# The last layer of an eight-core transformer stack: routing and sorting of the first half inside the attention, bias products on 128 rows, eight selector buffers

## The chip, the cores and the metric

The kernel runs as one program on the 8 cores of one Trainium2 chip. Each core holds its own 1,024 of the 8,192 tokens and all the weights; the cores exchange nothing. The metric is the device time in microseconds of the slowest core, one launch. Engines are called PE (TensorE), DVE (VectorE), ACT (ScalarE), POOL (GpSimd) and SP (SyncE, which starts DMAs).

## The reference, cut to what matters

Four pairs of attention and feed-forward (FFN) follow one another, each `x = layernorm(x + f(x))`, on `x` of 32 x 256 x 128 in float32. The change touches the last pair only:

```python
def _L3_attn_ref(x, Wq, bq, Wk, bk, Wv, bv):        # 8 heads of 16
    q, k, v = ((x @ W + b).reshape(b_, n, 8, 16) for W, b in ...)
    scores = jnp.einsum('bngh,bmgh->bnmg', q, k) / sqrt(128)
    probs = softmax(scores, axis=-1)                # over the 8 heads
    return jnp.einsum('bnmg,bmgh->bngh', probs, v).reshape(b_, n, 128)

def _L3_ffn_ref(x, Wgate, bgate, W1, b1, W2, b2, Wg, bg, Wl, bl, W3, b3):
    topv, topi = top_k(x @ Wgate + bgate, 2)        # of 8 experts
    combine = softmax(topv) put at topi
    z = (x @ W1[e] + b1[e]) * (x @ W2[e] + b2[e])   # 128 -> 256
    g = z @ Wg[e] + bg[e]                           # 256 -> 256
    o = g * sigmoid(g) * (z @ Wl[e] + bl[e])
    y = o @ W3[e] + b3[e]                           # 256 -> 128
    return sum over e of combine[e] * y
```

## The kernel before, in words

The program is written by hand, engine by engine: each engine has one stream of instructions in the order of the code, and waits on semaphores that others raise. `of()` gives the semaphore and value for the shared ones, `W()` for those counted by step. A core's 1,024 tokens are 8 tiles of 128, worked in two halves, steps 0 and 1 (`STEPS`), of 4 tiles each (`TPI`).

**Attention of the last layer** (`attn3` on each engine). A step handles its half in four groups of queries, u = 0 to 3, whose scores have 128 x 2,048 elements (8 heads of 256 keys). For each u: scores on PE (L1837), maximum over heads and subtraction on DVE (L2487, L2489), exponential on ACT (L1217), sums over heads as matmuls with the identity on PE (L1852), reciprocal on DVE (L2496), and the product of exponential and reciprocal on POOL (L824, L827). The last group's first five heads are multiplied on DVE (L2500, `last_probabilities`), the other three on POOL. Then the context (L1867) and its turning back (L1877), the residual on DVE (L2505), and a layer norm, whose reciprocal root is made on POOL (`inverse_std`, L679 and L681). In step 1 the queues have room: POOL subtracts the float32r upper part of large FFN weights from the weights (`lower_part`, L706; the list is `SPLIT["a3"]`), to keep what rounding took away, and clears the stage for the bias rows (L807). `rest` does two more such subtractions on DVE (L2539).

**FFN of the last layer** (`ffn3`, POOL `experts3`). Each half's 512 tokens go to two experts each, 1,024 rows, and are sorted by expert into 15 slots of 128 rows (`NS`; `SLOTS` is 30 for both halves), each slot with one expert. For a half, in this order:

1. `turn_x` on PE (L1320) transposes the tokens, ACT copies them (`take_xT`), and PE makes the logits of the router (L1913).
2. `route` on DVE (L2342 to L2363) picks the two largest of 8 in 13 small instructions, each waiting for the one before; ACT makes their softmax as a tanh (L1235); `marks` (L2552 to L2554) writes the two weights and the one-hot sum.
3. `ranks` on PE (L1923 to L1926) counts, by 14 matmuls of 8 columns, how many earlier rows went to each expert; `bases`, `places` and `experts` on DVE (L2560 to L2582) turn the counts into each row's place and each slot's expert.
4. `sort` on POOL (L716) scatters each token to its two places in DRAM, by 8 indirect DMAs; `take_slots` on SP (L626) loads the sorted rows back.

Then the slots run through a pipeline: transpose of the slot's rows (`turn_slot`, L1944), first product (`first`, L1955 the bias, L1957 the weights), `z = x1 * x2`, its transpose (`turn_z`, L1966), gate product (`gate`, L1977 the bias, L1981 twelve matmuls), `o`, its transpose (`turn_o`, L1991), down product (`down`, L2001 the bias, L2003). One period of it holds the gate of slot m-1, the down product of slot m-2 and the first product of slot m. A bias is added by a matmul of its own: its left side is a selector (`select` on POOL, L736), which is 1 in the rows of the slot's expert, and its right side `bias_rows`, with the upper part of the biases in rows 0 to 31 and what rounding left in rows 32 to 63. The selector of slot n has one of four buffers, `sel3[0:64, n % 4]`, and waits for the down product of slot n-4. The first half's results are gathered back (`gather`, L726) in slots 19 to 22, and `combine` on DVE (L2611) adds the two weighted results to each token.

In the code before, all of points 1 to 4 of the first half stands at the beginning of `ffn3`, behind the whole attention, only `turn_x` between the two contexts of step 1. The second half's stands inside the slot loop: logits at m = 1, ranks at m = 5, its `sort` from slot 8.

## Time and profile before

| | us |
|---|---|
| median of 3 runs (lowest to highest) | 818.54 (813.78 to 818.95) |
| the profiled execution | 817.36 |
| its span on the slowest core, core 4 | 815.6 |
| spans of all cores | 807.3 to 815.6 |
| mean granted clock of the cores | 0.885 to 0.903 |
| PE busy (share of the span) | 663.6 (81%) |
| PE weight loads | 462.5 (57%) |
| DVE busy | 439.7 (54%) |
| ACT busy | 378.9 (46%) |
| POOL busy | 279.8 (34%) |

The span runs from the first to the last record of a core; 1.8 us of the execution's time lie around it. All rows below are of core 4. A share of busy time is a mean over nine stages (four pairs and the loading), so it tells of no stage by itself.

### The profile page before, as it was taken

The page shows a single profiled execution, that of the slowest core. Times are in us where ns is not written, and L with a number is a line of the kernel's source. Part 1 is how long each engine was busy: PE and PEld are TensorE (multiplying, and loading weights), DVE is VectorE, ACT ScalarE, POOL GpSimd, SP SyncE. Part 2 cuts the span into 40 slices and gives each one's busy share as a digit, 9 for nine tenths or more (in the row PEclk, how much of TensorE's full clock was granted, in tenths as well). Part 3 has the DMA queues.
Part 4 walks back from the last instruction along what each step waited for, and adds up shares of the span by engine and source line. Part 5 has one row for each costly group of instructions (what it writes and reads, how often), then busy time and mean ns, then how long its engine had stood idle before and what let it go on. Part 6 is the DMA issues. An engine that isn't in the chain of part 4 may idle for free.

```text
span 815.6 us, 11299 instructions; the slowest of 8 cores (807.3 to 815.6 us)
## 1 busy us (share of the span) xinstructions
PE 663.6 (81%) x3766; PEld 462.5 (57%) x3766; DVE 439.7 (54%) x895; ACT 378.9 (46%) x703; POOL 279.8 (34%) x255
## 2 busy tenths in 40 slices
PE   5799889997999877689999977777233999999880
PEld 3566557785565335357756744545122777777660
DVE  5877643315787224866666687977640323324222
ACT  3687774533776636345645565634101323333230
POOL 3156631001000034646626622529623014141104
PEclk9999999996898899989999997979655879999795
DMA  2221500000000260000000029000002001210011
GB/s 60 67 83 29 114 1 1 1 1 0 2 2 3 76 151 1 0 2 1 0 1 1 1 90 280 1 0 4 1 6 68 8 10 39 62 37 21 10 30 39
DMA packets 36665, 26.61 MB, mean 33 GB/s; under 512 B 4801, under 2 KB 34802, under 8 KB 36610
## 3 DMA queue, kind: packets, MB, share of 16 engines
q1 hardware_dynamic: 35586, 23.79, 10.7%
q0 software_dynamic: 1024, 2.10, 0.9%
q8 instruction: 33, 0.54, 0.3%
q14 instruction: 22, 0.18, 0.1%
HBM read 20.25 MB, written 5.51 MB: 32 GB/s over the span
## 4 chain that ended last, share of the span: by engine, by line
PE 66%; DVE 14%; POOL 6%; issue 6%; ACT 5%; DMA 2%; SPq 1%; POOLq 0%; DVEq 0%; ACTq 0%
PE banks L1493 10%; PE banks L1981 6%; PE banks L1526 5%; PE banks L1403 4%; PE banks L1773 4%; PE banks L1350 4%; PE banks L1957 4%; PE banks L1362 3%; PE banks L1386 3%; PE banks L2003 2%; PE banks L1955 2%; PE banks L1977 2%; ACT early L910 1%; DVE max L2487 1%; DVE neg_max L2144 1%
## 5 line engine op out<-in xcount | busy, mean ns | idle before, releaser
L2144 DVE TENSOR_REDUCE neg_max<-banks 128x4 f32<-128x1024 f32 x64 | 78.3, 1224 | 31.1 <-PE banks L1362 21.2
L817 POOL TENSOR_TENSOR early<-early 128x512 f32<-128x512 f32 (+1 forms) x48 | 71.4, 1510 | 53.7 <-DVE early L2401 30.8
L1493 PE MATMUL banks<-xTr,early_r 128*128 128x512 f32 (+1 forms) x304 | 81.4, 412 | 6.7 <-DVE early L2401 6.7
L1493 PEld LDWEIGHTS banks<-xTr,early_r 128*128 128x128 f32 (+1 forms) x304 | 55.5, 188 | 26.0 <-DVE early L2401 7.2
L910 ACT ACTIVATE early<-banks 128x1024 f32<-128x1024 f32 x64 | 64.8, 1013 | 5.7 <-PE banks L1386 5.1
L2408 DVE TENSOR_TENSOR early_r<-early,wg_upper 128x512 fp32r<-128x512 f32 (+2 forms) x52 | 43.9, 850 | 35.5 <-ACT wg_upper L1146 35.5
L1350 PE MATMUL banks<-xT,aug 128*128 128x256 f32 x192 | 56.9, 426 | 2.7 <-DVE early L2121 1.5
L736 POOL TENSOR_SCALAR mid_r<-aw 64x128 fp32r<-64x128 f32 x30 | 18.0, 601 | 103.0 <-PE banks L2003 102.8
L1362 PE MATMUL banks<-k_p,q_p 64*128 64x256 f32 (+1 forms) x256 | 35.1, 354 | 12.3 <-DVE neg_max L2144 10.3
L2604 DVE TENSOR_TENSOR mid<-banks,mid 128x256 f32<-128x256 f32 x30 | 12.7, 424 | 56.4 <-ACT mid L1259 54.6
L1350 PEld LDWEIGHTS banks<-xT,aug 128*128 128x128 f32 x192 | 36.6, 210 | 10.1 <-DVE early L2121 2.2
L1526 PE MATMUL banks<-early_r,w_upper 128*128 128x512 f32 x128 | 41.8, 400 | 0.1
L687 POOL TENSOR_TENSOR rstd<-mv,epsc 128x2 f32<-128x2 f32 x8 | 1.7, 214 | 115.1 <-DVE mv L2173 115.1
L1362 PEld LDWEIGHTS banks<-k_p,q_p 64*128 64x128 f32 (+1 forms) x256 | 21.3, 203 | 34.5 <-issue 17.1
L2593 DVE TENSOR_TENSOR mid<-banks,mid 128x256 f32<-128x256 f32 x30 | 12.7, 424 | 51.3 <-ACT mid L1247 43.3
L2401 DVE TENSOR_TENSOR early<-banks,early 128x512 f32<-128x512 f32 (+2 forms) x52 | 35.5, 683 | 5.2 <-PE banks L1493 5.1
L1403 PE MATMUL banks<-early 128*32 128x256 f32 x512 | 38.0, 419 | 0.0
L1386 PE MATMUL banks<-q_p,k_p 64*128 64x256 f32 (+1 forms) x256 | 32.2, 331 | 7.0 <-ACT early L910 5.1
L1981 PE MATMUL banks<-wg_upper,mid_r 128*128 x120 | 37.4, 322 | 0.0
L1137 ACT ACTIVATE early<-banks 128x512 f32<-128x512 f32 (+2 forms) x52 | 31.0, 597 | 13.0 <-PE banks L1493 10.7
L1852 PE MATMUL banks<-mid,ident 128*128 128x256 f32 x128 | 30.9, 396 | 6.4 <-ACT mid L1217 6.4
L1259 ACT ACTIVATE mid<-banks 128x256 f32<-128x256 f32 x30 | 11.5, 384 | 52.2 <-PE banks L1981 50.7
(301 smaller groups left out, 1643.6 us busy)
## 6 DMA issues: line engine op xcount, KB each, us to landing
early<-in_L_ffn_h_wT SPq DMA_DIRECT2D x8, 256.0 KB, 2.8
early<-in_L_ffn_W SPq DMA_DIRECT2D x2, 1024.0 KB, 9.7
early<-in_L_ffn_Wg SPq DMA_DIRECT2D x2, 1024.0 KB, 14.1
early<-in_L_ffn_Wl SPq DMA_DIRECT2D x2, 1024.0 KB, 13.4
sorted<-max SPq DMA_DIRECT2D x2, 960.0 KB, 8.5
aug<-sorted SPq DMA_DIRECT2D x6, 320.0 KB, 3.4
result<-mid SPq DMA_DIRECT2D x30, 64.0 KB
mid<-in_L_ffn_Wg SPq DMA_DIRECT2D x1, 1408.0 KB, 9.4
```

Source lines behind the costliest of these rows:

```text
L817: pool.tensor_tensor(h, h, share2[0:n, j % 2, :], op=ALU.mult).then_inc(s["scaled"], 1)
L910: act.activation(pT[g % 2][:, 4 * pair:4 * pair + 4, :], banks[:, 0:2, :].rearrange("p b (k q) -> p (b k) q", k=2), ACT.Exp, scale=float(H ...
L1350: ins = pe.matmul(bk[:, j_ * S:(j_ + 1) * S], aug[:, j_, col, :], xT[:, o:o + S], start=True, stop=True)
L1362: ins = pe.matmul(bank[2 + m][:, q * S:(q + 1) * S], q_p[rows_, col, o + q * P:o + (q + 1) * P], k_p[rows_, col, o:o + S], start=True, sto ...
L1386: ins = pe.matmul(bank[m][:, half * S:(half + 1) * S], k_p[rows_, col, o + half * P:o + (half + 1) * P], q_p[rows_, col, o:o + S], start=T ...
L1403: ins = pe.matmul(bank[4][32 * hh:32 * hh + 32, 0:S], vh[:, b % 2 * 2 + k, HU * j + hh, :], pT[g % 2][:, 2 * hh + k, :], start=(k == 0), s ...
L1493: ins = pe.matmul(to, w[a], x[:, b, :], start=(k == 0), stop=(k == 2))
L1526: ins = pe.matmul(bank[c][:, :], w[a][:, k, c * P:(c + 1) * P], h[part][:, k, :], start=((part, k, a) == (0, 0, 0)), stop=((part, k) == OR ...
L1981: ins = pe.matmul(bank[2 + n % 2][:, g * I3:(g + 1) * I3], zr3[:, n % 2, a, f * P:(f + 1) * P], w[b][f][:, bass.ds(e, 1), :].rearrange("p ...
L2144: dve.tensor_reduce(neg_max[:, g % 2, :, 2 * pair:2 * pair + 2].rearrange("p q b -> p b q"), banks[:, 2:4, :].rearrange("p b (q n) -> p b ...
L2401: dve.tensor_tensor(h2[(9 * i + j) % 2][0:n, c, :], bank[2 + k % 2][0:n, :], act2[0:n, k % 2, :], ALU.mult)\
L2408: dve.tensor_tensor(h2r[1][b][0:n, c, :], h2[b][0:n, c, :], h2r[0][b][0:n, c, :].bitcast(F32), ALU.subtract)\
```

## The change

It has four parts.

1. **Routing and sort of the first half.** Points 1 to 4 above move into step 1 of the attention: `turn_x` behind the sums of u = 0, the logits behind those of u = 1, the ranks behind those of u = 2; `route` behind the reciprocal of u = 1, `marks` ahead of that of u = 2, `bases`, `places` and `experts` behind `last_probabilities`. The eight DMAs of the sort stand on POOL behind its last product and ahead of `inverse_std` of step 1. Two of the four `lower_part` move to step 0, the other two ahead of step 1's products. The bias copies, and a Silu that loads its table, move on ACT ahead of the attention's last output.
2. **Bias rows and selectors on 128 partitions.** `stage3`, `bias_rows` and `sel3` use all 128 partitions; rows 64 to 127 of stage and bias rows are zero, so that the products are the same.
3. **Eight selector buffers.** `select` of slot n waits for the down product of slot n-8; the first half's `gather` moves from slots 19 to 22 to slots 22 to 25, and its `inverse_std` from slot 25 to 28.
4. **The combine by halves.** `gathered0` and `gathered1` now count pairs of tiles and not halves of the tokens, and `combine` waits for tiles 0 and 1, adds them, and then for tiles 2 and 3.

```diff
-    sel3 = mid_r[:, at_r + 12 * P:at_r + 16 * P].rearrange("p (n c) -> p n c", n=4)
+    sel3 = mid_r[:, at_r + 12 * P:at_r + 20 * P].rearrange("p (n c) -> p n c", n=8)
...
-    stage3 = aug_flat[0:64, 0:BIASES]
+    stage3 = aug_flat[:, 0:BIASES]
-    bias_rows = [xTr[0:64, :, :].rearrange("p a n -> p (a n)"), k3[1][0:64, 0, 0:P]]
+    bias_rows = [xTr[:, :, :].rearrange("p a n -> p (a n)"), k3[1][:, 0, 0:P]]
...
-                                            bass.IndirectOffsetOnAxis(index[:, i, k, t:t + 1], 0)).then_inc(s[f"gathered{i}"], 16)
+                                            bass.IndirectOffsetOnAxis(index[:, i, k, t:t + 1], 0)).then_inc(s[f"gathered{t // 2}"], 16)
...
-                if n >= 4:
-                    pool.wait_ge(*of("y_full", n - 3))
-                pool.tensor_scalar(sel3[0:64, n % 4, :], whose_all[i][0:64, k:k + 1].broadcast_to([64, P]), row_id[0:64, :], None,
+                if n >= 8:
+                    pool.wait_ge(*of("y_full", n - 7))
+                pool.tensor_scalar(sel3[:, n % 8, :], whose_all[i][:, k:k + 1].broadcast_to([P, P]), row_id, None,
                                    ALU.is_equal).then_inc(s["sel"], 1)
...
-            for t in range(TPI):
-                sort(0, t)
             for n in range(SLOTS):
                 if NS > n >= 8 and n - 8 < TPI:
                     sort(1, n - 8)
-                if NS + 4 <= n < NS + 4 + TPI:
-                    gather(0, n - NS - 4)
-                if n == NS + 10:
+                if NS + 7 <= n < NS + 7 + TPI:
+                    gather(0, n - NS - 7)
+                if n == NS + 13:
                     inverse_std(s, 0)
...
-                    if i == STEPS - 1:
+                    if i == 0:
                         pool.wait_ge(*W(s, "last_p", i, 1, 1))
-                        lower_part(l, 2)
+                        lower_part(l, 0)
+                        lower_part(l, 1)
+                    else:
+                        for t in range(TPI):
+                            sort(0, t)
...
                 if i == STEPS - 2 and l == "a3":
                     pool.wait_ge(*W(s, "x_done", i, TPI, TPI))
-                    lower_part(l, 0)
-                    lower_part(l, 1)
-            if l == "a3":
-                lower_part(l, 3)
+                    lower_part(l, 2)
+                    lower_part(l, 3)
...
                 for u in range(4):
+                    if not more and u == 3:
+                        router_tanh(0)
                     act.wait_ge(*W(s, "sub_done", i, 4, 1 + u + 1))
                     act.activation(e3[u], e3[u], ACT.Exp, scale=float(P) ** -0.5).then_inc(s["exp_done"], 1)
+                    if not more and u == 1:
+                        take_xT(*after("a3", i))
...
+                if not more:
+                    act.wait_ge(sems["f3"]["b_loaded"], 32)
+                    act.copy(bias_rows[0], stage3[:, 0:4 * I3]).then_inc(sems["f3"]["b_upper"], 1)
+                    act.copy(bias_rows[1], stage3[:, 4 * I3:BIASES]).then_inc(sems["f3"]["b_upper"], 1)
+                    act.activation(table_load[:, 3:4], epsc[:, 0:1], ACT.Silu)
                 context_out(i, 0)
-                if not more:
-                    take_xT(*after("a3", i))
...
                     sums(i, u)
+                    if not more and u == 0:
+                        turn_x(*after("a3", i))
+                    if not more and u == 1:
+                        pe.wait_ge(w_loaded["f3"], NW["f3"])
+                        logits3(0)
+                    if not more and u == 2:
+                        ranks3(0)
...
-                pe.matmul(bank[n % 2][:, :], sel3[0:64, n % 4, :], bias_rows[0][:, 0:2 * I3], start=True, stop=False)
+                pe.matmul(bank[n % 2][:, :], sel3[:, n % 8, :], bias_rows[0][:, 0:2 * I3], start=True, stop=False)
...
+                    elif u == 2:
+                        marks(0)
                     inverse(i, u)
+                    if not more and u == 1:
+                        route(sems["f3"], 0, bank[5], bgate3, 0)
+                        route(sems["f3"], 0, bank[5], bgate3, 1)
                 last_probabilities(i)
+                if not more:
+                    bases(0)
+                    places(0)
+                    experts(0)
+                    rest(4)
                 resid(i, 0)
...
+                else:
+                    bias_lower()
+                    rest(5)
                 resid(i, 1)
...
-                dve.wait_ge(s[f"gathered{i}"], 16 * 2 * TPI)
-                for k in range(2):
-                    for t in range(TPI):
-                        dve.scalar_tensor_tensor(out=r[:, t, :], in0=yg3[:, k, t, :], scalar=parts3[:, i, k, t:t + 1],
-                                                 in1=r[:, t, :] if k else xres[:, i * TPI + t, :], op0=ALU.mult, op1=ALU.add)\
-                            .then_inc(s["summed"], 1)
-                    dve.wait_ge(*of("summed", (2 * i + k + 1) * TPI))
+                for h in range(2):
+                    dve.wait_ge(s[f"gathered{h}"], (i + 1) * 16 * TPI)
+                    for k in range(2):
+                        for t in range(2 * h, 2 * h + 2):
+                            dve.scalar_tensor_tensor(out=r[:, t, :], in0=yg3[:, k, t, :], scalar=parts3[:, i, k, t:t + 1],
+                                                     in1=r[:, t, :] if k else xres[:, i * TPI + t, :], op0=ALU.mult, op1=ALU.add)\
+                                .then_inc(s["summed"], 1)
+                        dve.wait_ge(*of("summed", 2 * TPI * i + 2 * (2 * h + k + 1)))
```

The other two bias products change in the same way as the first, and the functions `logits3`, `ranks3`, `rest`, `marks`, `bases`, `places`, `experts` and `bias_lower` are those of `ffn3` before, moved out of it.

On DVE, in step 1 of the attention, this stands behind the reciprocal of u = 1 before: the maximum and the subtraction of u = 3, the other reciprocals, and the product of five heads.

```order
L2496 RECIPROCAL mid<-banks 128x256 [waits a3_p_done,a3_sum_full]
L2487 TENSOR_REDUCE max3<-banks 128x256 [waits a3_sub_done,a3_s_full]
L2489 TENSOR_TENSOR mid<-banks,max3 128x2048 [waits a3_max_done]
L2496 RECIPROCAL mid<-banks 128x256 [waits a3_p_done,a3_sum_full] x2
L2500 TENSOR_TENSOR mid<-mid 128x1280 [waits a3_rec]
```

Now thirteen instructions of `route` (L2353 to L2374 of the changed kernel; the last of them opens these rows) stand between that reciprocal and the maximum, three of `marks` ahead of the third reciprocal, and `bases` begins behind the product of five heads.

```order
L2374 TENSOR_TENSOR rs<-rs 128x4 [waits f3_route]
L2555 TENSOR_REDUCE max3<-banks 128x256 [waits a3_sub_done,a3_s_full]
L2557 TENSOR_TENSOR mid<-banks,max3 128x2048 [waits a3_max_done]
L2496 TENSOR_SCALAR aw1<-rs 128x4 [waits f3_tanh]
L2497 TENSOR_SCALAR aw1<-rs 128x4 [waits f0_a_evac]
L2498 TENSOR_TENSOR rt<-rt 128x32 [waits f0_a_evac]
L2564 RECIPROCAL mid<-banks 128x256 [waits a3_p_done,a3_sum_full] x2
L2568 TENSOR_TENSOR mid<-mid 128x1280 [waits a3_rec]
L2504 TENSOR_TENSOR aw1<-banks,aw0 128x32 [waits f0_h_lower]
```

So the maximum and the subtraction of u = 3 moved behind the whole of `route`. (The names of waits such as f0_h_lower are those of semaphores that several stages share.)

On PE, from the last scores of step 1 to the first context, before:

```order
L1837 MATMUL banks<-q3_1,k3_1 128x256 x7
L1852 MATMUL banks<-mid,ident 128x256 [waits a3_rec,a3_exp_done]
L1852 MATMUL banks<-mid,ident 128x256 x7
L1852 MATMUL banks<-mid,ident 128x256 [waits a3_rec,a3_exp_done]
L1852 MATMUL banks<-mid,ident 128x256 x7
L1867 MATMUL banks<-mid,early 32x256 [waits a3_c_evac,a3_p_done]
```

Now the ranks stand ahead of the sums of u = 3 (the first and the last of their eight rows are here):

```order
L1864 MATMUL banks<-q3_1,k3_1 128x256 x7
L1879 MATMUL banks<-mid,ident 128x256 [waits a3_rec,a3_exp_done]
L1879 MATMUL banks<-mid,ident 128x256 x7
L1839 MATMUL banks<-rt,aw0 128x8 [waits f0_a_full]
...
L1841 MATMUL banks<-rt,ones_r 128x8 x4
L1879 MATMUL banks<-mid,ident 128x256 [waits a3_rec,a3_exp_done]
L1879 MATMUL banks<-mid,ident 128x256 x7
L1894 MATMUL banks<-mid,early 32x256 [waits a3_c_evac,a3_p_done]
```

The last sums of the attention now wait behind the ranks, and these for `marks`. On POOL, between step 0's last products and step 1's first:

```order
 L827 TENSOR_TENSOR mid<-mid 128x1024
 L827 TENSOR_TENSOR mid<-mid 128x768
+L706 TENSOR_TENSOR early_r<-early,w_upper 128x2048 x2
 L679 TENSOR_TENSOR rstd<-mv,epsc 128x4
 L681 TENSOR_TENSOR rstd<-rstd,mhalf 128x4
-L706 TENSOR_TENSOR early_r<-early,w_upper 128x2048 x2
-L807 MEMSET aug 64x1152
+L706 TENSOR_TENSOR early_r<-early,wg_upper 128x2048 x2
+L807 MEMSET aug 128x1152
 L824 TENSOR_TENSOR mid<-mid 128x1024
```

Two subtractions went ahead of the root of step 0, and two that stood at the attention's end took their place. Further on, behind step 1's last products (128x768), the eight DMAs of the sort now stand ahead of the root (L679), where a subtraction stood.

## Rows read from the trace of the kernel before

**Rows 1.** Page, part 2: PE's busy tenths in 40 slices of the span

```profile
PE   5799889997999877689999977777233999999880
```

**Rows 2.** Windows: PE, PEld, DVE, ACT, POOL busy (instructions); clock; DMA share; GB/s

```profile
670.00:748.00 78.00, 77.57 (x436) 58.21 (x435) 23.59 (x73) 27.67 (x96) 26.25 (x33) 1.00 0.14 41
```

**Rows 3.** Timeline ahead of the first slot: start, duration, engine, line, what

```profile
596.51 0.59 PE L1924 MATMUL banks<-rt,aw 128*128 128x8 f32 x2 [14.02 <-DVE rt L2554]
...
600.79 1.85 PE L1926 MATMUL banks<-rt,ones_r 128*128 128x8 f32 x8
...
604.76 0.17 DVE L2574 CAST aw<-aw 128x8 uint32<-128x8 f32 x1
...
605.84 3.09 POOL L716 DMA_INDIRECT sorted<-xres,aw  x1 [17.65 <-DVE aw L2574]
...
616.82 0.96 POOL L716 DMA_INDIRECT sorted<-xres,aw  x1 [0.30 <-issue]
...
622.26 0.47 PE L1944 MATMUL banks<-ident,aug 128*128 128x128 f32 x1 [19.61 <-DMA aug<-sorted]
```

**Rows 4.** Timeline of step 1 of the attention; the last line is all of L2500

```profile
548.49 9.02 POOL L706 TENSOR_TENSOR early_r<-early,w_upper 128x2048 fp32r<-128x2048 f32 x2 [4.24 <-DVE xres L2097]
...
554.46 1.75 DVE L2496 RECIPROCAL mid<-banks 128x256 f32<-128x256 f32 x1
...
558.46 2.35 POOL L824 TENSOR_TENSOR mid<-mid 128x1024 f32<-128x1024 f32 x1
...
562.67 3.72 PE L1852 MATMUL banks<-mid,ident 128*128 128x256 f32 x16 [0.98 <-ACT mid L1217]
...
565.41 2.33 POOL L827 TENSOR_TENSOR mid<-mid 128x1024 f32<-128x1024 f32 x1
...
570.03 4.10 POOL L827 TENSOR_TENSOR mid<-mid 128x1024 f32<-128x1024 f32 x2
...
L2500 DVE TENSOR_TENSOR mid<-mid x2: 1492/3672/5852, 529.6 to 569.6; 128x1280 f32<-128x1280 f32 x2
```

**Rows 5.** Timelines of DVE and of POOL in the FFN before, its router

```profile
339.84 7.28 DVE L2344 TENSOR_TENSOR rt<-rt,pref 128x32 f32<-128x32 f32 x1
...
340.12 6.95 POOL L706 TENSOR_TENSOR mid_r<-mid,w_upper 128x1024 fp32r<-128x1024 f32 x3
```

**Rows 6.** Timeline of one period of the slots, PE and DVE

```profile
703.35 0.49 PE L1955 MATMUL banks<-xTr,mid_r 64*128 64x512 f32 x1
...
707.28 0.32 PE L2001 MATMUL banks<-k,mid_r 64*128 64x128 f32 x1
...
707.53 0.71 PE L2003 MATMUL banks<-early,mid 128*128 x4
...
707.93 0.41 DVE L2597 TENSOR_TENSOR mid_r<-banks,mid_r 128x256 fp32r<-128x256 f32 x1
...
708.17 0.50 PE L1955 MATMUL banks<-xTr,mid_r 64*128 64x512 f32 x1
708.60 0.50 PE L1957 MATMUL banks<-w_upper,mid_r 128*128 x1
708.94 0.39 PE L1957 MATMUL banks<-early_r,mid_r 128*128 x1
```

**Rows 7.** Timeline of PE in the FFN before: a product with 16 rows

```profile
399.20 0.40 PE L1773 MATMUL banks<-wg_upper,mid_r 96*128 96x512 f32 x1
399.43 0.39 PE L1773 MATMUL banks<-early_r,w_upper 96*128 96x512 f32 x1
399.75 0.49 PE L1759 MATMUL banks<-early_r,k 16*128 16x512 f32 x1
400.17 3.03 PE L1493 MATMUL banks<-xTr,early_r 128*128 128x512 f32 x12
```

**Rows 8.** Chain of waits ahead of slot 8's first product: start, duration, what

```profile
674.08 0.43 issue
```

**Rows 9.** Chain of waits, its end

```profile
806.61 1.15 DVE r L2611 x4
```

167 lines of the change are left out of this document (78 added, 89 removed).

## The prediction

> **What bounds the kernel now.** I read the page first, and of it the second part, busy tenths in 40 slices [rows 1]: TensorE is near full in most slices, falls to 2 and 3 tenths in the 29th to 31st (571 to 632 us) and is at 9 tenths behind them. The last layer is therefore two things: a hole of some 40 us ahead of it, and then a stretch in which TensorE is the bound. The windows say the second in numbers: of 78 us it is busy 77.57, at a granted clock of 1.00 (its 2.4 GHz level), with no other engine at half [rows 2]. Then the timeline of the hole [rows 3], in which each step waits for the one before on another engine: routing on VectorE up to 596.51, the rank matmuls on TensorE from there to 602.64, the index from VectorE at 604.93, eight indirect DMAs on GpSimd from 605.84 to 617.78, the reload of the sorted rows through SyncE, and the first slot's transpose at 622.26. The attention's second half is the last view [rows 4]: VectorE waits there for GpSimd's multiplications, which stand without a gap from 558.46 to 567.74, and later from 567.70 to 574.13.
>
> **Part 1, the routing and the sort of the first half move into the attention.** Were both free there, the hole would lose nearly all of this up to the last DMA's end at 617.78. They are not free, and the price is in how VectorE and GpSimd meet. A tiny tensor_tensor of the router (128x32) took 7.28 us in the layer before, from 339.84 to 347.12, while GpSimd ran subtractions back to back to 347.07 [rows 5]. The attention shows it too: VectorE's product of five heads, 1.49 us in step 0, took 5.85 us from 569.6 on and so ended 1.3 us behind GpSimd's last of three products, at 574.13 [rows 4]. So a VectorE operation with two SBUF operands waits for GpSimd's current operation, or for its whole run. The routing has eight such among its 13 instructions, and now begins right behind the second reciprocal, at 554.46 + 1.75 = 556.2.
>
> The Trainium skill, SBUF — State Buffer, "SBUF: two separate sides", has the pair of ports that the two share as an exclusive lock for the whole instruction, against VectorE operations with two SBUF inputs when GpSimd's reads SBUF. The trace agrees (7.28 us, as long as GpSimd's run). By it GpSimd's memset of the bias stage would let VectorE through.
>
> At 556.2 GpSimd is in its last weight subtraction (to 557.5: 548.49 + 9.02; the two that run there are now numbers 2 and 3, and 0 and 1 stand in step 0, where GpSimd was idle), then clears the stage for 1.0, and then multiplies for queries u = 0 and 1 without a gap until 567.74, since both reciprocals are there. If VectorE passes during the memset and then waits once for each of four operations, the routing ends at 568.3; if it waits for the whole run, 567.8 + 2.3 = 570.1. I take 569.5 in place of 559.1 without the lock. Behind it on VectorE stands the last maximum and subtraction (before right behind that reciprocal), so the attention itself is late by 13 us from here:
> - maximum and subtraction 4.5: 574.0; marks 0.65: 574.7 (GpSimd now waits itself, for the third reciprocal, so nothing blocks);
> - ranks on TensorE, 6.1 at half clock as in rows 3, since TensorE idled from 561.6: 580.8. The last column sums are queued behind them and cost 3.72 at full clock [rows 4] and by the clock's ratio at most twice that; I take 5.5: 586.3;
> - reciprocal 1.8: 588.1; five heads on VectorE 1.5, three on GpSimd until 591.2. Bases and places have 2.2 of work and block once on GpSimd: index at 593.0;
> - the DMAs start 0.9 later, as before (604.93 to 605.84), the first takes 3.1 because the same weight subtraction (2.3) runs beside it, seven more at 1.26: 605.8. New is that the bias subtraction (1.5) and the second weight subtraction (2.3) fall among them: 0 to 3.8 more, I take 2: 607.8;
> - reload to first transpose 4.5, as 617.78 to 622.26: 612.3.
>
> GpSimd's reciprocal root of the second half now stands behind eight DMAs, so the layer norm ends near 610.3 and not 589.05; selectors start there and are ready at 611, still ahead of 612.3. Gain of part 1: 622.3 - 612.3 = 10 us. Bounds: the sort alone not lengthened and sums at full clock give 14; full exclusion on both sides and sums at half clock give 6. The Silu table load now sits where ScalarE is idle; it hid under matmuls before: 0.
>
> **Part 2, bias products on 128 partitions.** In the steady slot of 4.81 us (703.35 to 708.17) [rows 6] three products with 64-row weights stand alone among 128-row ones. From the start of one with 512 columns to the next matmul it takes 0.43 (708.17 to 708.60), and the next step takes 0.34 (708.60 to 708.94), where 0.23 to 0.25 is the pace of 512 columns. This pace, and the same price for a lone 16-row product, are seen in the layer before [rows 7]: 0.23 between two products of 96 rows (399.20 to 399.43), 0.32 and 0.42 to the next start ahead of the 16-row one and behind it, and 3.03 for the twelve of 128 rows that follow. The whole price is 0.09 (0.32 less 0.23) + 0.20 (0.43 less 0.23) + 0.11 (0.34 less 0.23) = 0.40 us a product, 1.2 us a slot at most. The lowest reading counts only the steps behind the three products (0.20 twice, and for the 128-column one 0.25, 707.28 to 707.53, of which half is its own work): 0.5 a slot. I take 0.9, nearer to the upper, since the four passes behind the small product take 0.64 (707.53 to 708.17), so that more than the first step is stretched there too. Thirty slots: 27 us; slots at 1.2 GHz would save more each, which I leave in the range.
>
> The Trainium skill, TensorEngine Tiling (Array Packing), "Key Properties", says that changing the tiling mode drains TensorE, and 64 rows are a mode of their own. The trace agrees (0.43 against 0.23).
>
> Is TensorE still the bound at 3.9 us a slot? Over the 16 slots of rows 2 ScalarE is busy 27.67 us and VectorE 23.59, 1.7 and 1.5 a slot. The tightest loop is transpose of z, copy, subtraction, next gate product: the transpose is 0.3 ahead of 707.28, the subtraction ends at 708.34 [rows 6], so it needs 1.4; the next gate product comes some 2.1 behind that transpose even in fast slots. So yes, but with two places of less. The sort of the second half has its index in slot 6, and the selector of slot 8 stands behind 0.3 and a pair of DMAs at 1.26 (3.4 with itself). Before, the product of slot 8 waited 0.43 for it [rows 8]; two slots that are 0.9 shorter make that about 2. And the combine in slot 24 holds VectorE for 7 us as before, so that slot saves 0.3 and not 0.9. Together -2: **25 us**. Eight selector buffers: a selector has 0.6 of work in a slot and was made a slot and more ahead; they gain nothing, and moving the gather by three slots costs nothing, as it must be ready only by slot 23.
>
> **Part 3, the tail.** The combine now runs by halves. VectorE's two groups of four, 1.15 each, the first at 806.61 [rows 9], become one group behind the last landing: 1.15 less, and perhaps 0.4 lost where the first half meets GpSimd's DMAs. I take 0.8.
>
> **Sum.** 10 + 25 + 0.8 = 36 us from the profiled 817.4 (span 815.6 and 1.8 around it): 781. That run lies 1.2 under the median of the runs, 818.5; I forecast 781.5. A measurement of this kernel tells about 1% (8 us) from no change.
>
> **The rivals.**
> (a) No lock in the attention. VectorE slips between GpSimd's operations, as one scaled subtraction seems to elsewhere. Then routing ends at 559.1, the index is there at 581, the sort ends near 593.5, first slot at 598: 14 us more, 767. Against it stand the 7.28 and the 5.85.
> (b) The 128-row products save little: the 0.43 belongs to the product, not to the change of rows, and only part 1 and the tail stay: 817.4 - 10.8 and the smallest reading of a third of the 0.5 (5 us): 802 to 807, say 804. For it: such products also change the number format next to a neighbour. Against it: the 16-row product, and 0.25 throughout among twelve of 128 rows (3.03 / 12).
> The Trainium skill, TensorE: Matmul & The Clock Gate, "Why this matters for your kernels", says that one small-K matmul takes the time of a full one. By this rule alone (b) holds; rows 7 speak of the step around it, not of it alone, and there the trace disagrees (0.42 against 0.23).
> (c) Slower. Everything queued on VectorE behind the routing is late, and the routing's starvation repeats: if marks, bases and places, the second half's root and the eight DMAs each meet a run of the other engine (10 us once more, and the DMAs doubled to 20), the first slot starts at 632 and not at 612, and with (b) beside it the time is 817.4 + 10 - 5 = 822. It decides once the lock costs the first slot 29 us (598 of rival (a) to 627); in the main case it costs 14.
>
> **How the numbers follow.** Main case 0.68, its own range 774 to 790 (part 1 from 6 to 14, slots from 0.7 to 1.1). (a) 0.14. (b) 0.14. (c) 0.02. The last 0.02 is a bound that I do not see, within 1%. The range 766 to 796 leaves out the low part of (a) and nearly all of (b). Faster by over 1% holds in the first two and in most of (b): 0.95; within 1% 0.03; slower 0.02.
>
> **What would show it.** Right: a router tensor_tensor of several us at 556 to 568; ranks near 575 at clock 0.5; first slot transpose near 612; a slot of 3.9; a wait of some 2 us ahead of the first product of slot 8. Wrong: a slot that stays over 4.5 (part 2), a first slot before 602 (lock) or after 620.

## The result, and the profile after

The changed kernel takes 776.59 us in the median of 4 runs (773.58 to 778.29), the kernel before 818.53 beside it. The ratio is 0.9496, with a 95% interval of 0.9449 to 0.9544: 5.0% faster. The forecast was 781.5 in a range of 766 to 796; its sum took 36 us from the profiled run of the kernel before, 817.4. The profiled execution of the changed kernel takes 775.5, with a span of 773.7 on its slowest core, which is core 3 now.

The profile after stands beside [rows 1]. The hole of three slices is still there, now the 30th to 32nd, with 4, 6 and 1 tenths in place of 2, 3 and 3; a slice is 19.3 us here and was 20.4:

```profile
PE   4799889997899978687999999496746198999780
```

To compare cores that are shifted against each other, one point serves in all kernels below: the start of the reciprocal of u = 1 in step 1 of the attention, called R. From R to the first slot's transpose is the front; from the first to the thirtieth bias product of `first` are the slots; from there to the end is the tail. The means over the 8 cores, worked out from the timeline of each core:

```
                                    R     front   slots    tail   mean span
before                            551.7   68.0    157.7    32.7   811.8
changed                           552.4   55.8    127.3    30.8   767.9
forecast for the changed kernel           57.8
```

The differences are 12.2 in the front, 30.4 in the slots and 1.9 in the tail. (Between the transpose and the first bias product lie 1.6 us in both kernels.)

**The front, on VectorE.** The timeline of VectorE on core 3. Its first line is R, the reciprocal of [rows 4]; the others are the routing's operations with two SBUF operands that [rows 5] gave reason to expect:

```profile
557.55 1.75 DVE L2564 RECIPROCAL mid<-banks 128x256 f32<-128x256 f32 x1
...
559.60 0.72 DVE L2354 TENSOR_TENSOR rt<-rt,rs 128x32 f32<-128x32 f32 x1
560.35 0.19 DVE L2355 TENSOR_TENSOR rt<-rt,pref 128x32 f32<-128x32 f32 x1
...
561.47 2.15 DVE L2354 TENSOR_TENSOR rt<-rt,rs 128x32 f32<-128x32 f32 x1
563.64 2.27 DVE L2355 TENSOR_TENSOR rt<-rt,pref 128x32 f32<-128x32 f32 x1
...
566.17 2.04 DVE L2357 TENSOR_TENSOR rt<-rt,rs 128x32 f32<-128x32 f32 x1
568.25 2.23 DVE L2374 TENSOR_TENSOR rs<-rs 128x4 f32<-128x4 f32 x1
```

And GpSimd in the same stretch:

```profile
551.22 9.05 POOL L706 TENSOR_TENSOR early_r<-early,wg_upper 128x2048 fp32r<-128x2048 f32 x2 [3.95 <-DVE xres L2108]
560.19 1.08 POOL L807 MEMSET aug<- 128x1152 f32 x1
561.20 2.36 POOL L824 TENSOR_TENSOR mid<-mid 128x1024 f32<-128x1024 f32 x1
563.50 2.37 POOL L827 TENSOR_TENSOR mid<-mid 128x1024 f32<-128x1024 f32 x1
565.81 2.36 POOL L824 TENSOR_TENSOR mid<-mid 128x1024 f32<-128x1024 f32 x1
568.10 2.36 POOL L827 TENSOR_TENSOR mid<-mid 128x1024 f32<-128x1024 f32 x1
```

Lay the ends side by side. The first tensor_tensor that waits ends at 560.32, GpSimd's subtraction at 560.27. Then VectorE passes during the clearing, with five operations of 0.18 or 0.19 each. Then each of four more ends with one of GpSimd's products (563.62 with 563.56, 565.91 with 565.87, 568.21 with 568.17, 570.48 with 570.46). A TENSOR_REDUCE at 565.95, inside a product, took 0.19, and a tensor_tensor that reads PSUM, at 559.21 inside the subtraction, 0.13: these are not held. The routing takes 11.3 us, of which 9.4 are in these five rows.

**The front, on TensorE and at the sort.** Ranks, last sums and the first slot's transpose on PE; then the sort on GpSimd, against [rows 3]:

```profile
575.57 0.60 PE L1839 MATMUL banks<-rt,aw 128*128 128x8 f32 x2 [10.53 <-DVE rt L2498]
...
581.57 6.54 PE L1879 MATMUL banks<-mid,ident 128*128 128x256 f32 x16
...
613.25 0.47 PE L1957 MATMUL banks<-ident,aug 128*128 128x128 f32 x1 [16.81 <-DMA aug<-sorted]
```

```profile
595.63 3.12 POOL L715 DMA_INDIRECT sorted<-xres,aw  x1 [2.54 <-DVE aw L2518]
...
600.35 2.24 POOL L715 DMA_INDIRECT sorted<-xres,aw  x1 [0.27 <-issue]
...
607.77 0.96 POOL L715 DMA_INDIRECT sorted<-xres,aw  x1 [0.27 <-issue]
```

**The slots.** The chain of waits of one period, before (core 4) and after (core 3), gives what each bias product (the first line of each pair) costs with the matmuls behind it. Before:

```profile
703.42 0.42 PE banks L1955
703.85 0.91 PE banks L1957 x3
...
705.08 0.43 PE banks L1977
705.51 1.62 PE banks L1981 x12
...
707.35 0.25 PE banks L2001
707.60 0.64 PE banks L2003 x4
```

After:

```profile
710.11 0.23 PE banks L1968
710.34 0.70 PE banks L1970 x3
...
711.37 0.23 PE banks L1990
711.60 1.44 PE banks L1994 x12
...
713.25 0.06 PE banks L2014
713.31 0.50 PE banks L2016 x4
```

The bias products themselves are shorter by 0.19, 0.20 and 0.19, and the matmuls behind them by 0.21, 0.18 and 0.14: 1.11 a slot. The period went from 4.81 to 3.69 (sixteen and more of them on each core, alike within 0.03).

### The profile page after: what moved, and what is told of

Its sections match the earlier page's. It is cut to its first block, busy times and chain, and to the rows that moved or that the text cites. A ratio compares the mean times of both kernels' runs of the same rounds, so it can differ in the third digit from the quotient of the medians.

```text
span 773.7 us, 11299 instructions; the slowest of 8 cores (761.2 to 773.7 us)
## 1 busy us (share of the span) xinstructions
PE 633.1 (82%) x3766; PEld 459.4 (59%) x3766; DVE 442.1 (57%) x895; ACT 379.0 (49%) x704; POOL 282.9 (37%) x255
## 3 DMA queue, kind: packets, MB, share of 16 engines
q1 hardware_dynamic: 35586, 23.79, 11.1%
## 4 chain that ended last, share of the span: by engine, by line
PE 65%; DVE 14%; ACT 6%; issue 6%; POOL 3%; DMA 2%; SPq 0%; POOLq 0%; another core or an unknown queue 0%; DVEq 0%; ACTq 0%
PE banks L1500 10%; PE banks L1994 6%; PE banks L1533 6%; PE banks L1780 5%; PE banks L1410 5%; PE banks L1357 4%; PE banks L1369 3%; PE banks L1393 3%; PE banks L1970 3%; PE banks L1879 2%; DVE max L2555 2%; PE banks L2016 2%; ACT early L912 2%; DVE mid L2557 1%; POOL sorted L715 1%
## 5 line engine op out<-in xcount | busy, mean ns | idle before, releaser
L1369 PE MATMUL banks<-k_p,q_p 64*128 64x256 f32 (+1 forms) x256 | 35.9, 361 | 13.2 <-DVE neg_max L2155 10.1
L1879 PE MATMUL banks<-mid,ident 128*128 128x256 f32 x128 | 35.6, 441 | 4.2 <-ACT mid L1227 4.2
L2636 DVE TENSOR_TENSOR mid<-banks,mid 128x256 f32<-128x256 f32 x30 | 12.7, 424 | 43.4 <-ACT mid L1270 40.6
L1879 PEld LDWEIGHTS banks<-mid,ident 128*128 128x128 f32 x128 | 28.4, 226 | 12.0 <-ACT mid L1227 5.7
L679 POOL TENSOR_TENSOR rstd<-mv,epsc 128x4 f32<-128x4 f32 x12 | 2.4, 199 | 89.8 <-DVE mv L2103 89.7
L715 POOL DMA_INDIRECT sorted<-xres,aw x16 | 19.4, 1212 | 41.2 <-DVE aw L2518 37.8
L1994 PE MATMUL banks<-wg_upper,mid_r 128*128 x120 | 34.0, 293 | 0.0
```

What stands on the lines that cost most here:

```text
L1369: ins = pe.matmul(bank[2 + m][:, q * S:(q + 1) * S], q_p[rows_, col, o + q * P:o + (q + 1) * P], k_p[rows_, col, o:o + S], start=True, sto ...
L1879: ins = pe.matmul(bank[6 + u % 2][:, 0:S], ident[:, :], e3[u][:, h, :], start=(h == 0), stop=(h == HEADS3 - 1))
L1994: ins = pe.matmul(bank[2 + n % 2][:, g * I3:(g + 1) * I3], zr3[:, n % 2, a, f * P:(f + 1) * P], w[b][f][:, bass.ds(e, 1), :].rearrange("p ...
```

## The experiments

The table of stretches for all of them, worked out as above (us, means over 8 cores):

```
                                    R     front   slots    tail
before, 128 rows                  554.4   68.1    125.0    31.9
changed, 64 rows                  552.8   57.5    156.2    31.8
changed, 96 rows                  553.3   57.5    128.0    30.9
changed, four selector buffers    553.6   55.8    125.6    30.9
changed, GpSimd's order           551.9   50.7    127.2    30.8
changed, early subtractions       551.9   52.5    127.1    30.8
changed, combine spread           552.0   55.5    120.7    30.7
all four                          551.9   48.6    116.2    30.7
routing behind the scores         557.1   38.5    116.8    30.8
locks moved off                   552.3   39.9    120.2    30.7
changed, once more                552.0   55.4    126.1    30.8
96 rows, stage cleared on 128     552.4   55.8    129.4    30.8
```

R moves by 2 to 3 us between runs of kernels that are alike ahead of it (551.7 before, 554.4 with only the rows changed), so that much of a time is not the edit's.

**1. Rows alone.** The kernel before, with this edit and its like on the bias rows, the selectors and the other two bias products:

```diff
-    stage3 = aug_flat[0:64, 0:BIASES]
+    stage3 = aug_flat[0:128, 0:BIASES]
-                pe.matmul(bank[n % 2][:, :], sel3[0:64, n % 4, :], bias_rows[0][:, 0:2 * I3], start=True, stop=False)
+                pe.matmul(bank[n % 2][:, :], sel3[0:128, n % 4, :], bias_rows[0][:, 0:2 * I3], start=True, stop=False)
```

> The kernel before with nothing changed but stage, bias rows and selectors on 128 partitions (four selector buffers, routing where it was). If the 1.12 us that each of the thirty slots lost (4.81 to 3.69) belong to the row count of the three bias products alone, the slot is 3.69 here too and the time 818.5 - 33 = 785 to 788, the hole ahead of the first slot as before. If the moved routing, the eight buffers or the new order of GpSimd's work have a share in the shorter slot, the slot stays above 3.9 and the time above 791.

786.8 us, ratio 0.9597 (0.9565 to 0.9629). The period is 3.69, the slots are 32.7 us shorter, the tail 0.8, the front unchanged. The row count alone does it. The second sort's wait is here too: the chain of waits ahead of slot 8's first product (core 5) has

```profile
667.78 1.84 issue
```

**2. Rows undone.** The changed kernel with 64 rows, by this edit and its like:

```diff
-    stage3 = aug_flat[:, 0:BIASES]
+    stage3 = aug_flat[0:64, 0:BIASES]
-                pe.matmul(bank[n % 2][:, :], sel3[:, n % 8, :], bias_rows[0][:, 0:2 * I3], start=True, stop=False)
+                pe.matmul(bank[n % 2][:, :], sel3[0:64, n % 8, :], bias_rows[0][:, 0:2 * I3], start=True, stop=False)
```

> The changed kernel with stage, bias rows and selectors back on 64 partitions, all else as changed. Row count alone: slots of 4.81 us again, 776.6 + 32 = 806 to 810, the first slot as early as in the changed kernel (55.8 us behind the second reciprocal of the attention's step 1). Rival, that buffers and order gave part of it: under 804.

807.98, ratio 0.9878 (0.9844 to 0.9911). The period is 4.81 again, and what the other three parts of the change give without the rows is 1.2%. But the front is 57.5 and not 55.8, which the expectation did not have; experiment 12 takes that up.

**3. Rows at 96.** The same edit with `0:96` in place of `0:64`.

> The changed kernel with stage, bias rows and selectors on 96 partitions. If the price is that of a change of the row mode, and products of 96 rows stand in the same mode as those of 128 (0.23 us between two of 96 rows in the layer before), the time is that of the changed kernel, 776.6 within 3, with a slot of 3.69. If it goes by how many rows are left out, half of it comes back: 792, slot 4.25.

784.26, ratio 0.959 (0.955 to 0.963), outside the 3 us that were expected. The stretch in question agrees with the first theory: the period is 3.69 to 3.73, and the slots take 128.0 against 127.3, where half of the price back would have been 142. In the front are 1.7 us more (again 57.5), and 0.9 in R. But the execution with the profile is the shortest, 777.38, and the other three took 782.63 to 787.65; what made those longer is not on record. (Experiment 12, which also has 96 rows, takes 777.63.) In the profiled slots, then, 96 rows cost within 0.03 us a slot of what 128 cost, and 64 cost 1.1 us a slot more: a step, not a slope.

**4. Four selector buffers again.**

```diff
-                if n >= 8:
-                    pool.wait_ge(*of("y_full", n - 7))
+                if n >= 4:
+                    pool.wait_ge(*of("y_full", n - 3))
```

together with `n % 4` in place of `n % 8` wherever a selector is named, the gather in slots 19 to 22 and the root at slot 25, as before.

> The changed kernel with four selector buffers again, and with them the gather in slots 19 to 22 and the reciprocal root at slot 25, as before (part 3 undone). My theory: a selector has 0.6 us of work and is made more than a slot ahead, so nothing changes, 776.6 within 2. Rival: with slots of 3.69 us a selector that waits for the product four slots back comes late behind the indirect DMAs of the second sort and of the gather, which adds 3 to 8 us, 780 to 785, with PE waiting ahead of the first product of slots 8 to 12 or 19 to 23.

773.71, ratio 0.944 (0.9422 to 0.9459). That is 2.9 under the changed kernel, where 2 either way was expected. The slots are 1.7 us shorter and not 3 to 8 longer, so the rival falls and the eight buffers gain nothing. Whether they cost a little stays open: the changed kernel's own second run below takes 772.04, with slots of 126.1.

**5. GpSimd's two subtractions moved from ahead of the products to behind them.**

```diff
+                        if i == STEPS - 1 and u == 1:
+                            pool.wait_ge(*W(sems["f3"], "gap", 0, 1, 1))
+                            lower_part(l, 2)
+                        if i == STEPS - 1 and u == 2:
+                            lower_part(l, 3)
```

> The changed kernel with GpSimd's two weight subtractions of the attention's step 1 moved: the third one behind the products of u = 1, and not before the routing is done, the fourth behind the products of u = 2. Lock theory (a VectorE operation with two SBUF operands waits for GpSimd's current operation): the products of u = 0 and 1 then start 8 us earlier, so only the two of u = 1 still meet the routing, which ends 6 us behind its start and not 11.2 (559.2 to 570.4 in the changed kernel); everything behind it is 5 us earlier, 771 to 772. Rival, that the routing is slow there for its own chain of semaphores or for PE's sake: it takes 11 us again, 776.6. Second rival, that the moved subtractions delay the third reciprocal's products: no gain although the routing is short.

771.54, ratio 0.9434 (0.9378 to 0.9491). The front is 5.1 shorter. VectorE's timeline (core 7) shows two waits where there were five, ending at 560.40 and 562.70 with the two products that GpSimd had left (560.35 and 562.65), and 0.16 or 0.19 for every operation behind them:

```profile
558.22 2.18 DVE L2357 TENSOR_TENSOR rt<-rt,rs 128x32 f32<-128x32 f32 x1
560.43 2.27 DVE L2358 TENSOR_TENSOR rt<-rt,pref 128x32 f32<-128x32 f32 x1
...
562.96 0.19 DVE L2360 TENSOR_TENSOR rt<-rt,rs 128x32 f32<-128x32 f32 x1
```

```profile
560.31 2.34 POOL L827 TENSOR_TENSOR mid<-mid 128x1024 f32<-128x1024 f32 x1
```

The routing's instructions and their semaphores are the same; only GpSimd's work beside them is another. Both rivals fall.

**6. VectorE's two weight subtractions ahead of the sort,** into its idle time behind the third reciprocal:

```diff
                     inverse(i, u)
+                    if not more and u == 2:
+                        rest(4)
+                        rest(5)
...
                     experts(0)
-                    rest(4)
...
                     bias_lower()
-                    rest(5)
```

> The changed kernel with VectorE's two weight subtractions (2.3 us each) moved from beside the sort to behind the third reciprocal, where VectorE was idle for 11 us. If it is they that stretch the sort's first DMA to 3.12 us and its third to 2.24 (0.96 to 1.06 for the others), the eight DMAs take 10 us and not 13.1, and the first slot starts 3 us earlier: 773.5. Rival, that the first DMA of a run is long by itself: 3.1 stays, and at most 1.3 is gained, 775 to 777.

772.57, ratio 0.9456 (0.9377 to 0.9535). The front is 3.2 shorter. The eight DMAs now take 1.22 and seven times 0.96 or 0.97, and the price turned up where it costs less: a subtraction of 2.3 took 4.43 beside GpSimd's products of 2.35, which took 4.27 and 4.39. VectorE's row, then GpSimd's:

```profile
573.65 4.43 DVE L2483 TENSOR_TENSOR early_r<-early,k 128x2048 fp32r<-128x2048 f32 x1
```

```profile
571.66 4.27 POOL L824 TENSOR_TENSOR mid<-mid 128x1024 f32<-128x1024 f32 x1 [6.80 <-DVE mid L2564]
...
589.45 1.22 POOL L715 DMA_INDIRECT sorted<-xres,aw  x1 [2.54 <-DVE aw L2518]
```

So the waiting goes both ways, and an indirect DMA's issue on GpSimd is held by VectorE's subtraction as a product is.

**7. The combine of the first half, spread.** In the changed kernel the combine and the layer norm are one block. VectorE's timeline (core 3), from the last operation ahead of the block to the first behind it, reads

```profile
717.52 0.41 DVE L2629 TENSOR_TENSOR mid_r<-banks,mid_r 128x256 fp32r<-128x256 f32 x1
717.85 0.60 DVE L2644 SCALAR_TENSOR_TENSOR r<-mid,aw,xres 128x128 f32<-128x128 f32 x2
...
723.17 1.27 DVE L2108 TENSOR_SCALAR xres<-r,mv,rstd 128x128 f32<-128x128 f32 x4 [1.44 <-POOL rstd L681]
724.36 0.41 DVE L2625 TENSOR_TENSOR mid<-banks,mid 128x256 f32<-128x256 f32 x1
```

The edit cuts it into pieces (two of the combine's instructions each, the statistics, the moments, the scaling), behind `z_lower` and ahead of `gated` of slots 22 to 26:

```diff
+                if m == NS + 8:
+                    combine(0, [1])
+                if m == NS + 9:
+                    combine(0, [3])
+                if m == NS + 10:
+                    norm_moments(0)
+                if m == NS + 11:
+                    norm_scale(0)
...
-                if m == NS + 8:
-                    combine(0)
-                    layer_norm(s, 0)
+                if m == NS + 7:
+                    combine(0, [0])
+                if m == NS + 8:
+                    combine(0, [2])
+                if m == NS + 9:
+                    norm_stats(0)
```

> The changed kernel with the first half's combine and layer norm cut into seven pieces of 0.5 to 1.2 us that stand in VectorE's gaps (0.94 and 1.38 us) of slots 22 to 26, in place of one block of 6.5 us in slot 23. If the two long periods there (8.97 and 5.3 us for 3.69) are the block alone, they go back to 3.69 each: 6.9 us less, 769.7. Rival, that every added piece delays the product or the gated product behind it by its own length, since the loop over transpose, copy and subtraction is as tight as TensorE: 2 us, 774.6.

767.39, ratio 0.9376 (0.9315 to 0.9437). The periods there are 3.68 to 3.70, and the slots 6.6 us shorter.

**8. All of it.** The edits of 5, 6 and 7, and these, which start the second half's sort two slots later and compute its index in two pieces:

```diff
-                if NS > n >= 8 and n - 8 < TPI:
-                    sort(1, n - 8)
+                if NS > n >= 10 and n - 10 < TPI:
+                    sort(1, n - 10)
...
                 if m == 6:
                     bases(1)
-                    places(1)
...
+                if m == 7:
+                    places(1)
```

> All of it together: GpSimd's order, the early subtractions and the spread combine of the three kernels beside this one, and also the second sort moved from slots 8 to 11 to slots 10 to 13 (so that the selectors of slots 8 and 9 stand ahead of it) and its index computed in two pieces. If the gains add: 776.6 - 5 - 3 - 6.9 - 2 (the wait ahead of slot 8) - 1.5 (the index in one block of 2.2 us) = 758. If the front is then held by something else, such as the last sums or the reload, 763 to 765.

758.84, ratio 0.927 (0.9195 to 0.9345). Against the changed kernel the front is 7.2 shorter and the slots 11.1. The eighth period, the one ahead of slot 8's first product, goes from 6.31 (mean of the cores) to 3.70, so the wait there was the second sort's.

**9. The routing behind the last subtraction.** On VectorE:

```diff
                     elif u == 2:
+                        route(sems["f3"], 0, bank[5], bgate3, 0)
+                        route(sems["f3"], 0, bank[5], bgate3, 1)
                         marks(0)
                     inverse(i, u)
-                    if not more and u == 1:
-                        route(sems["f3"], 0, bank[5], bgate3, 0)
-                        route(sems["f3"], 0, bank[5], bgate3, 1)
```

with the ranks behind the sums of u = 3, and the subtractions as its expectation says.

> The kernel with all four edits, and its front ordered anew so that the routing neither holds the attention nor meets GpSimd: on VectorE the routing and the marks stand behind the last subtraction (u = 3) and not ahead of its maximum, the ranks on PE behind the last sums, the third weight subtraction of GpSimd in its idle time of step 0, the fourth behind the sort, and VectorE's two behind the moments of the layer norm. By the lock theory the routing starts when GpSimd's products of u = 1 end and takes 3 to 4 us, the index is ready about 21 us behind the start of the second reciprocal (33 us with the four edits alone, 36.9 in the changed kernel), and what the subtractions cost beside and behind the sort takes 4 us of that back: first slot 6 us earlier, 752 to 754 where the four edits gave 758.8. Rival: the sort, its reload and GpSimd's other work are the bound of the front, whatever VectorE does: 757 to 759.

756.15, ratio 0.9235 (0.9198 to 0.9272). The routing takes 2.8 us and meets nobody; the index is ready 20.2 us behind R (561.92 to 582.11), and the front is 38.5, 10.1 less. That is more than expected, but the time shows only 2.7 of it, and lies between the 752 to 754 of the theory and the 757 of the rival. VectorE's timeline (core 5) tells of a part of the rest, in the layer norms' scaling, four small operations that take 1.11 together elsewhere:

```profile
552.75 3.11 DVE L2109 TENSOR_SCALAR xres<-r,mv,rstd 128x128 f32<-128x128 f32 x4
...
581.94 0.17 DVE L2519 CAST aw<-aw 128x8 uint32<-128x8 f32 x1
...
597.03 5.29 DVE L2109 TENSOR_SCALAR xres<-r,mv,rstd 128x128 f32<-128x128 f32 x4 [5.90 <-POOL rstd L681]
```

They stand beside the two GpSimd subtractions that were moved here:

```profile
550.49 4.53 POOL L706 TENSOR_TENSOR early_r<-early,wg_upper 128x2048 fp32r<-128x2048 f32 x1 [0.44 <-ACT wg_upper L884]
...
596.99 4.48 POOL L706 TENSOR_TENSOR early_r<-early,wg_upper 128x2048 fp32r<-128x2048 f32 x1
```

The first adds 2.0 us ahead of R, the second 1.1 between the first transpose and the first bias product. R itself stands 5.2 later than in experiment 8; the other 3.2 are of the size of R's scatter. The kernel before had the same wait, which its rows did not show: its scaling took 5.28 from 583.77 on, beside a subtraction of 4.49 from 583.70 on (core 4).

**10. These two locks moved off,** with **11. the changed kernel once more** beside it:

```diff
                     pool.memset(stage3, 0.0).then_inc(sems["f3"]["b_zeroed"], 1)
+                    lower_part(l, 2)
...
-                    lower_part(l, 2)
                     pool.wait_ge(*W(s, "x_done", i, TPI, TPI))
-                if i == STEPS - 1 and l == "a3":
-                    lower_part(l, 3)
...
+                if n == 2:
+                    lower_part("a3", 3)
                 select(n)
```

> The kernel before this one (routing behind the last subtraction) with its two remaining locks moved: GpSimd's third weight subtraction stands behind the layer norm's scaling of step 0 (which it held from 1.1 to 3.1 us) and the stage's clearing, and the fourth behind the selectors of slots 0 and 1 (it held the scaling of step 1 from 1.1 to 5.3 us and, with it, the first slot). Lock theory: 2.0 us ahead of the second reciprocal and 1 to 1.5 between the first transpose and the first bias product, 3 to 3.5 us less than 756.2: 752.5 to 753.5, with the scaling at 1.1 us in both places. Rival: the scaling is slow there for another reason and stays long, 756.

> The changed kernel once more, with no edit, beside the kernel above on the same chip, so that the two have a common measure: 773 to 778.

752.54, ratio 0.9195 (0.9177 to 0.9213), and 772.04 for the changed kernel, ratio 0.9456 (0.9408 to 0.9504). The scaling takes 1.11 in both places:

```profile
547.32 1.11 DVE L2109 TENSOR_SCALAR xres<-r,mv,rstd 128x128 f32<-128x128 f32 x4
...
591.58 1.11 DVE L2109 TENSOR_SCALAR xres<-r,mv,rstd 128x128 f32<-128x128 f32 x4 [4.68 <-POOL rstd L681]
```

The time is where it was expected, by a sum that is not all as expected: the front grew by 1.4, since the products of u = 1 now end later and the routing meets the last of them once (a tensor_tensor of 2.11 on core 4, 1.96 to 2.32 on all). The profiled execution is the longest of the five, 762.2; its slots of 120.2 hold long periods on cores 5 to 7, of which the last section tells. This is the fastest version, 2.5% under the changed kernel on the same chip.

**12. The clearing.** In experiments 2 and 3 the routing waited for the subtraction as before, and then not four times but once, for 10.13 to 10.17 us, on every core. VectorE and GpSimd of the kernel with 96 rows (core 5):

```profile
554.95 1.05 DVE L2354 TENSOR_TENSOR rt<-rt,rs 128x32 f32<-128x32 f32 x1
556.04 10.16 DVE L2355 TENSOR_TENSOR rt<-rt,pref 128x32 f32<-128x32 f32 x1
```

```profile
555.89 1.06 POOL L807 MEMSET aug<- 96x1152 f32 x1
...
563.81 2.34 POOL L827 TENSOR_TENSOR mid<-mid 128x1024 f32<-128x1024 f32 x1
```

The wait begins inside a clearing of 96 partitions and ends with the fourth product (566.15). The last kernel has 96 rows as in experiment 3 and this one edit:

```diff
-                    pool.memset(stage3, 0.0).then_inc(sems["f3"]["b_zeroed"], 1)
+                    pool.memset(aug_flat[:, 0:BIASES], 0.0).then_inc(sems["f3"]["b_zeroed"], 1)
```

> The kernel with bias rows and selectors on 96 partitions, in which GpSimd now clears the stage on all 128 partitions, all else as in it. In the kernels with 64 and 96 rows one VectorE operation of the routing waited 10.15 us, from inside the clearing to the end of all four products, on every core; with 128 rows it passed inside the clearing and five operations waited 0.7 to 1.1, 2.15, 2.27, 2.04 and 2.23 us. If it is the clearing's partitions that decide (a clearing of 128 lets VectorE pass, one of fewer does not), the routing shows the five waits again and the first transpose stands 55.8 us behind the second reciprocal. Rival: the row count of the selectors or bias rows shifts something else, and the 10.15 us and the 57.5 us stay.

777.63, ratio 0.952 (0.9464 to 0.9576). The five waits are back on all 8 cores (0.88 to 1.08, then about 2.15, 2.26, 2.04 and 2.23), and the front is 55.8. The operation that waited 10.16 us before now passes inside the clearing:

```profile
554.14 0.19 DVE L2355 TENSOR_TENSOR rt<-rt,pref 128x32 f32<-128x32 f32 x1
```

## Why the prediction was right where it was, and where it was off

**Part 1, forecast 10, measured 12.2.** The mechanism held: the routing meets GpSimd's products, holds the attention behind it, and the index for the sort is ready 37.2 us behind R (594.75 less 557.55), forecast 38.5. Experiments 5 and 9 show that it is the meeting and nothing else in the routing. The terms one by one: the routing ended 12.9 behind R, and 15.0 was taken. Of the two readings, a wait for each operation or for the whole run, about the mean was taken; in this kernel it was each operation. The clearing let VectorE through, as assumed, but only because the change also widened it to 128 partitions; on 64 it would have been the other reading (experiments 2, 3 and 12), 1.7 us later at the first slot. The forecast did not know of that, so here it had luck. Ranks: 6.1 forecast, 6.1 measured (575.57 to 581.7, at a granted clock of 0.50). Last sums: 5.5 taken, 6.5 measured. The sort: 14.8 forecast from index to last DMA, 14.0 measured, with the two stretched DMAs (3.12 and 2.24) behind VectorE's subtractions (experiment 6). Reload: 4.5 both.

The Trainium skill, SBUF — State Buffer, "SBUF: two separate sides", has an exclusive lock between a VectorE operation with two SBUF inputs and a GpSimd one that reads SBUF, and between a VectorE operation in a 2-port mode and any GpSimd one. The five rows and experiment 5 agree with the first (2.0 to 2.3 us each in the waits for a product). The scaling of experiment 9, which has one SBUF tensor and two columns of scalars as operands, was held for 5.29 in place of 1.11; it may be the second case, but no row here shows in which mode it ran. The clearing reads nothing, and on 64 or 96 partitions it held VectorE all the same (experiment 12): there the measurement goes against the page's rule, and decides.

**Part 2, forecast 27 in thirty slots, measured 32.7 for rows alone.** The mechanism held and the size was off: 0.9 a slot was taken and 1.11 measured. The upper reading of 0.40 a product, which was named as an end, is near for all three (0.40, 0.38 and 0.33), the small product of 128 columns included: its price hardly shrinks with its columns. The Trainium skill, TensorEngine Tiling (Array Packing), "Key Properties", with its drain at a change of mode, fits this and the step between 64 and 96 rows.

**The term of less 2** came out right as a total, and its pieces did not. From one first product to the next there are 29 periods; at 1.12 each they would give 32.5, and the changed kernel has 30.4. The wait ahead of slot 8's first product was forecast at about 2, and the chain of waits (core 3) has it, against 0.43 in [rows 8]:

```profile
652.41 2.00 issue
```

By the mean of the cores that period grew from 5.42 to 6.31, so it is 2.0 short of the common gain, where about 1.6 was taken. It belongs to the shorter slots and not to the moved routing, since experiment 1 has it as well. The combine's slot was to save 0.3 and grew from 8.67 to 8.92, 1.4 short, where 0.6 was taken; but the one behind it went from 7.42 to 5.20, 1.1 more than the common gain. Four of the first seven periods (2, 3, 6 and 7) gained 7.2 together in place of 4.5, which the sum did not have, and the long periods of the last section take some 2 us of that back.

**The buffers, forecast 0:** nothing gained (experiment 4).

**Part 3, the tail, forecast 0.8:** with 64 rows in both, the tail is 31.8 against 32.7, so the halves give 1.0 (1.15 less a little), and the rows the other 0.9 in the last slots, which the sum had among the thirty.

**The sum.** 12.2 + 30.4 + 1.9, less 0.6 by which R stands later, is the 43.9 between the mean spans; 36 was forecast. The miss of 8 us is 2.2 in the front, 5.4 in the slots and 1.1 in the tail, less the 0.6. Most of what the slots and the tail have more is the price of a bias product (0.2 a slot). The slowest core gained less than the mean, 41.9 (815.6 to 773.7), so the time came out 4.9 under the 781.5.

**The rivals.** (a), no lock, falls with the five waits. It would have had a front of 43.5 (598 less 554.46). Experiment 9, whose routing meets nobody but stands in another place, has 38.5. (b), that the rows save little, falls with experiment 1. (c) needed the first slot 29 us late for the lock; it cost 14 in the forecast, and 12.3 in the run (55.8 less 43.5).

## What to carry to other kernels

Before moving small VectorE operations beside GpSimd work, count those with two SBUF operands: each waited here for one GpSimd operation, and everything queued on VectorE behind them waits too. Look at the others as well, as the scaling with one SBUF tensor was held in the same way. The same move, put where GpSimd is idle and with the weight subtractions out of its way, was worth another 16 us of front (55.8 to 39.9). A lone matmul with 64 rows among 128-row ones cost 0.33 to 0.40 us here, which zero rows up to 96 or 128 save; and work inserted into a pipeline stage should be cut to the gaps of its engine (6.6 us here).

## What the runs showed of the hardware that was not expected

GpSimd's memset lets VectorE pass when it covers 128 partitions, and holds it when it covers 64 or 96, and a wait that begins in such a memset lasts through the whole run behind it (10.15 us through four products), where one that begins in a product ends with it. That the memset's partitions decide is shown by experiment 12; why the wait then lasts so long is not.

Some cores show one or two periods of 5 to 12 us among those of 3.69, in slots 10 and 11 or 20 and 21, in the changed kernel and in its kin (11.71 and 10.33 on core 7 of the kernel of experiment 10, 11.00 on core 6, 7.51 on core 5). They stand beside GpSimd's indirect DMAs of the second sort or of the gather. In the period of 11.71 ScalarE is late three times: at its Silu and at the copy of the next first product, as the timeline of that core shows, and between them for 2.87 us at the copy of a result.

```profile
641.54 0.38 ACT L1271 ACTIVATE mid<-banks 128x256 f32<-128x256 f32 x1 [3.28 <-remote]
...
649.44 0.37 ACT L1259 COPY mid<-banks 128x256 f32<-128x256 f32 x1 [4.12 <-remote]
```

"Remote" means that the profile found nothing on this core that ended the wait. Of the three only the copy of a result waits for a store in the program, and SyncE spends 0.32 us on issuing each store, so the stores alone do not explain it. What holds ScalarE there is open.
